# Attention softmax sums: the first 1024 keys summed on ScalarE over the maximum products, one round of ones on TensorE instead of three

**Profiler page.** The page is one execution under the profiler, slowest core; times in us unless marked ns, Lnnn a source line. Parts: engine busy times, 40 slices in busy tenths (PEclk is TensorE's granted clock), DMA queues, the critical chain, the costliest instruction groups (busy, mean ns, idle before and its releaser), DMA issues. The chain is left out here.

```text
span 4811.5 us, 79875 instructions
## 1 busy us (share of the span) xinstructions
PE 4537.0 (94%) x23064; PEld 2716.6 (56%) x23064; DVE 3174.6 (66%) x5606; ACT 2399.4 (50%) x4818; POOL 3344.1 (70%) x1734
## 2 busy tenths in 40 slices
PE   6889999999999999999999999999999759998887
PEld 4546666666666566666666665666666224333655
DVE  4468887787788778878887887888788352221111
ACT  1326666666566666666665665666566420000111
POOL 1339998898899889888988998899889338200111
PEclk9979999999999999999999999999999889999988
DMA  4221110100010010001100100100010231111444
GB/s 154 87 72 43 39 45 24 38 22 24 21 37 23 20 37 23 22 21 37 25 20 19 41 23 20 37 23 23 21 37 19 77 112 46 35 35 60 144 144 116
DMA packets 206438, 224.74 MB, mean 47 GB/s; under 512 B 100221, under 2 KB 116605, under 8 KB 205504
## 3 DMA queue, kind: packets, MB, share of 16 engines
q1 hardware_dynamic: 189584, 195.10, 13.8%
q0 software_dynamic: 14848, 17.12, 1.6%
q10 hardware_dynamic: 1584, 7.47, 0.4%
HBM read 124.31 MB, written 86.07 MB: 44 GB/s over the span
## 5 line engine op out<-in xcount | busy, mean ns | idle before, releaser
L586 POOL TENSOR_TENSOR pool_sum<-pool_sum,probs 128x1024 f32<-128x1024 f32 x1152 | 2755.0, 2391 | 243.7 <-ACT probs L634 151.3
L739 DVE TENSOR_REDUCE chunk_max<-ps_max 128x1 f32<-128x512 f32 x4096 | 2509.4, 682 | 576.7 <-PE ps_max L648 575.7
L634 ACT ACTIVATE probs<-ps_s 128x512 f32<-128x512 f32 x4096 | 2066.6, 624 | 605.7 <-PE ps_s L655 605.5
L655 PE MATMUL ps_s<-q_ext,k_ext 98*128 98x512 f32 x4096 | 1707.4, 417 | 17.3 <-issue 15.9
L648 PE MATMUL ps_max<-k_ext,q_ext 96*128 96x512 f32 x4096 | 1649.3, 405 | 14.5 <-DVE chunk_max L739 9.7
L648 PEld LDWEIGHTS ps_max<-k_ext,q_ext 96*128 96x128 f32 x4096 | 1267.8, 310 | 168.6 <-DVE chunk_max L739 28.0
L655 PEld LDWEIGHTS ps_s<-q_ext,k_ext 98*128 98x128 f32 x4096 | 777.9, 190 | 473.1 <-issue 450.9
L663 PE MATMUL ps_acc<-probs,v_ext 128*32 128x512 f32 x8192 | 990.2, 601 | 1.0 <-ACT probs L634 1.0
L663 PEld LDWEIGHTS ps_acc<-probs,v_ext 128*32 128x32 f32 x8192 | 214.4, 109 | 441.0 <-issue 439.7
L586 POOL TENSOR_TENSOR pool_sum<-probs 128x1024 f32<-128x1024 f32 x128 | 304.0, 2375 | 178.8 <-ACT probs L634 178.6
L676 PE MATMUL ps_s<-probs,v_ext 128*32 128x512 f32 x2560 | 351.3, 592 | 0.0
(11 more groups left out here) (173 smaller groups left out, 2539.6 us busy)
## 6 DMA issues: line engine op xcount, KB each, us to landing
acc_parts<-acc_copy SPq DMA_DIRECT2D x512, 64.0 KB, 2.0
q_ext<-q_part SPq DMA_DIRECT2D x384, 64.0 KB, 1.8
q_part<-early SPq DMA_DIRECT2D x16, 1024.0 KB, 5.6
wg<-in_L_ffn_w_gate_dram SPq DMA_DIRECT2D x16, 704.0 KB, 5.2
wu<-in_L_ffn_w_up_dram SPq DMA_DIRECT2D x16, 704.0 KB, 9.7
x_row<-x SPq DMA_DIRECT2D x34, 256.0 KB, 2.7
xg<-blank SPq DMA_DIRECT2D x16, 529.0 KB, 3.1
slot_rows<-xg SPq DMA_DIRECT2D x16, 529.0 KB, 3.8
```

What stands on the lines that cost most here:

```text
L586: pool.tensor_tensor(pool_sum[n][:, :], before[:, :], probs[i][:, :], ALU.add).then_inc(pool_step, 1)
L634: act.activation(probs[j][:, m * BLK:(m + 1) * BLK], ps_s[:, place_of(kt, first), :], ACT.Exp, scale=SCALE).then_inc(exp_done, 1)
L655: pe.matmul(ps_s[:, place_of(kt, first), :], k_ext[:, kt * P:(kt + 1) * P], q_ext[v][:, :], start=True, stop=True).then_inc(s_done, 1)
L739: ve.tensor_reduce(chunk_max[n][:, i // CHUNKS, i % CHUNKS:i % CHUNKS + 1], ps_max[:, i % 4, :], AX.X, ALU.max).then_inc(max_done, 1)
```

**Timings so far.**

| | before |
|---|---|
| median of 3 runs | 4821.15 us (4818.14 to 4821.82) |
| the profiled execution | 4813.21 us, span 4811.5 us |
| PE busy | 4537.0 us (94%) |
| POOL busy | 3344.1 us (70%) |
| DVE busy | 3174.6 us (66%) |
| ACT busy | 2399.4 us (50%) |
| GpSimd's additions, L586 | 2755.0 + 304.0 us, 1280 instructions |
| VectorE's reductions, L739 | 2509.4 us, 4096 instructions |
| ScalarE's exponentials, L634 | 2066.6 us, 4096 instructions |

**Reference program.**

```python
# T = 4096 tokens, 512 wide; 16 heads of 32 with one shared key and value head
h = layernorm(x) * (1 + ca) + sa
qkv = h @ w_attn                       # 16 query heads, one k, one v
q, k = rotary(q), rotary(k)
scores = q @ k.T * 32 ** -0.5          # per head 4096 x 4096
out = softmax(scores) @ v              # per head 4096 x 32
x = x + ga * (out @ w_out)
h = layernorm(x) * (1 + cb) + sb
x = x + gb * (routed_experts(h, 16 experts, top 4) + shared_expert(h))
```

**Patch.** ScalarE takes the exponentials of the first two chunks of maximum products (1024 keys) straight from their two banks, with the chunks' own maximum as bias, and accumulates them into `first_sum`. It happens once for each of the four query tiles of a unit, at the second pair of every four, after that pair's exponentials. VectorE reduces the two chunks in one instruction. A factor corrects for the difference to the full maximum, and GpSimd multiplies the two. GpSimd now adds the pairs 4 to 14 of `probs`, and the ones sum that and pair 15, in one round, at pair 9 of the next unit. TensorE may write the two banks again only after ScalarE has read them. GpSimd also takes over `scale` from VectorE, and the merges are cut finer and moved.

```diff
-SUM_VISIT = 5
+SUM_VISIT = 9
-POOL_PAIRS = 11
+COUNT_STEP = 5
+POOL_FIRST = 4
+POOL_LAST = 14
+POOL_STEPS = POOL_LAST - POOL_FIRST
+REDUCES = 28
+POOL_SCALES = 5
-MERGES = {(0, 5): (0, 1), (0, 9): (2,), (1, 5): (3,)}
+MERGES = {(0, 5): (0,), (0, 9): (1,), (0, 13): (2,), (1, 1): (4,), (1, 5): (3,)}
...
 # ScalarE
+            def sum_first(u, n, t, moved):
...
+                act.wait_ge(max_done, u * REDUCES + t * (CHUNKS - 1) + 1)
+                act.activation(first_bias[t % 2][:, :], chunk_max[n][:, t, 0:1], ACT.Copy, scale=-SCALE).then_inc(bias_ready, 1)
+                if moved is not None:
+                    act.wait_ge(first_moved[n], 32 * moved)
+                act.wait_ge(bias_ready, u * TPB + t + 1)
+                act.activation(unused[:, :], ps_max[:, 0:2, :].rearrange("p a n -> p (a n)"), ACT.Exp, bias=first_bias[t % 2][:, :],
+                               scale=SCALE, accum_out=first_sum[n][:, t:t + 1]).then_inc(first_summed, 1)
+
+            def find_factor(u, n):
+                act.wait_ge(below_ready, u + 1)
+                act.activation(factor[n][:, :], below[n][:, :], ACT.Exp, scale=SCALE).then_inc(factor_ready, 1)
...
                         act.activation(probs[j][:, m * BLK:(m + 1) * BLK], ps_s[:, place_of(kt, first), :],
                                        ACT.Exp, scale=SCALE).then_inc(exp_done, 1)
+                    ahead, jj = (1, j + LEAD) if j < PAIRS - LEAD else (2, j + LEAD - PAIRS)
+                    if j % GP == VISIT and not (last and s + ahead >= H):
...
+                        sum_first(u + ahead, m, jj // GP, moved)
...
 # TensorE
+            def free_bank(u, i):
...
+                if 0 <= (i - 4) % CHUNKS < 2:
+                    pe.wait_ge(first_summed, u * TPB + (i - 4) // CHUNKS + 1)
+                else:
+                    pe.wait_ge(max_done, u * REDUCES + reduced(i - 4))
...
-                halves = [probs[kt // 2][:, (kt % 2) * BLK:(kt % 2 + 1) * BLK] for kt in range(2 * POOL_PAIRS, KT)]
+                halves = [probs[kt // 2][:, (kt % 2) * BLK:(kt % 2 + 1) * BLK] for kt in range(2 * POOL_LAST + 2, KT)]
...
-                            pe.wait_ge(max_done, (u + 1) * KT + 2 * (j + LEAD) + m - 3)
+                            free_bank(u + ahead, 2 * jj + m)
                             max_product((v + ahead) % HPI, 2 * jj + m)
...
 # VectorE
             def reduce_chunk(n, i):
-                ve.tensor_reduce(chunk_max[n][:, i // CHUNKS, i % CHUNKS:i % CHUNKS + 1], ps_max[:, i % 4, :], AX.X, ALU.max).then_inc(max_done, 1)
+                t, part = i // CHUNKS, i % CHUNKS
+                if part < 2:
+                    ve.tensor_reduce(chunk_max[n][:, t, 0:1], ps_max[:, 0:2, :].rearrange("p a n -> p (a n)"), AX.X, ALU.max).then_inc(max_done, 1)
+                else:
+                    ve.tensor_reduce(chunk_max[n][:, t, part - 1:part], ps_max[:, i % 4, :], AX.X, ALU.max).then_inc(max_done, 1)
...
+                ve.tensor_reduce(below[n][:, :], neg_parts[:, :, 0::2], AX.X, ALU.add).then_inc(below_ready, 1)
...
 # GpSimd
+            def scale_first(group, g, old):
...
+                pool.tensor_tensor(sum_parts[g][:, 4, :], first_parts[g][:, 0, :], first_parts[g][:, 1, :], ALU.mult).then_inc(first_scaled, 1)
+
+            def scale(group, k, projected):
...
+                pool.tensor_tensor(att_t[:, k, :], weighed[:, :], inv_sum[:, :], ALU.mult).then_inc(att_ready, 1)
...
-                for i in range(1, POOL_PAIRS):
-                    pool.wait_ge(exp_done, event(u, 2 * i + 1, first) + 1)
+                for i in range(1, POOL_STEPS + 1):
+                    pool.wait_ge(exp_done, event(u, 2 * (POOL_FIRST + i) + 1, first) + 1)
```

More of the change, by code:

```diff
@@ L433, in attention_phase @@
         q_ext = [sb(f"q_ext{n}", [QX, BLK], F32R) for n in range(HPI)]
-        chunk_max = [sb(f"chunk_max{n}", [P, TPB, CHUNKS]) for n in range(2)]
-        neg_pair = sb("neg_pair", [P, TPB, 2])
+        chunk_max = [sb(f"chunk_max{n}", [P, TPB, CHUNKS - 1]) for n in range(2)]
+        neg_parts = sb("neg_parts", [P, TPB, 3])
+        below = [sb(f"below{n}", [P, TPB]) for n in range(2)]
+        factor = [sb(f"factor{n}", [P, TPB]) for n in range(2)]
+        first_sum = [sb(f"first_sum{n}", [P, TPB]) for n in range(2)]
+        first_bias = [sb(f"first_bias{n}", [P, 1]) for n in range(2)]
+        unused = sb("unused", [P, 2 * BLK])
         max_parts = [sb(f"max_parts{n}", [P, 2, TPB], F32R) for n in range(2)]
@@ L440, in attention_phase @@
         sum_copy = [sb(f"sum_copy{n}", [P, BLK]) for n in range(2)]
-        acc_parts = sb("acc_parts", [P, 4, BLK])
-        sum_parts = sb("sum_parts", [P, 4, BLK // HD])
+        acc_parts = [sb(f"acc_parts{n}", [P, 4, BLK]) for n in range(2)]
+        sum_parts = [sb(f"sum_parts{n}", [P, 5, BLK // HD]) for n in range(2)]
+        first_parts = [sb(f"first_parts{n}", [P, 2, BLK // HD]) for n in range(2)]
         weighed = sb("weighed", [P, BLK])
@@ L465, in attention_phase @@
         inv_stored, inv_spread = sem("inv_stored"), sem("inv_spread")
+        bias_ready, first_summed, below_ready, factor_ready = (sem(n) for n in ("bias_ready", "first_summed", "below_ready", "factor_ready"))
+        first_moved, first_scaled = [sem(f"first_moved{n}") for n in range(2)], sem("first_scaled")
         o_done, x2_ready, vstep = sem("o_done"), sem("x2_ready"), sem("vstep2")
@@ L490, in tail_sum_event, with reduced @@
             return UNITS * EVENTS - 1
+        def reduced(i):
+            return i + 1 if i < 0 else i // CHUNKS * (CHUNKS - 1) + max(1, i % CHUNKS)
         SUM_PLACE = (RING - 1 + SUM_AT) % RING
@@ L534, in spread_inverses, with move_acc, move_sums, move_first @@
                     sp.dma_start(inv_sum[v * HD:(v + 1) * HD, :], inv_rows[v:v + 1, :].broadcast_to([HD, BLK])).then_inc(inv_spread, 16)
-            def finish(u, v, n, copied_sums):
+            def move_acc(u, v, n, g):
                 sp.wait_ge(acc_copied, u + 1)
-                move(acc_copy[n], acc_parts, v, HD, acc_moved[n])
+                move(acc_copy[n], acc_parts[g], v, HD, acc_moved[n])
+            def move_sums(v, n, g, copied_sums):
                 sp.wait_ge(exp_done, copied_sums)
-                move(sum_copy[n], sum_parts, v, 1, sum_moved[n])
+                move(sum_copy[n], sum_parts[g], v, 1, sum_moved[n])
+            def move_first(u, v, n, g):
+                sp.wait_ge(factor_ready, u + 1)
+                for k, src in enumerate((first_sum[n], factor[n])):
+                    sp.dma_start(first_parts[g][v * HD:(v + 1) * HD, k, :], src[:, :]).then_inc(first_moved[n], 16)
             def unit(b, s, first, last):
@@ L549, in unit @@
                         load_queries(u + HPI - 1, before)
-                    finish(u - 1, before, 1 - n, sum_event(u - 1) + 1)
+                    turn_before = (s - 1) // HPI % 2
+                    move_acc(u - 1, before, 1 - n, turn_before)
+                if v == 1 and not (isinstance(u, int) and u == 1):
+                    spread_inverses(b * TURNS + s // HPI)
                 if not (last and s == H - 1):
                     place_maxima(u + 1, (v + 1) % HPI, 1 - n)
-                if v == 0 and not (isinstance(u, int) and u == 0):
-                    spread_inverses(b * TURNS + s // HPI)
+                    move_first(u + 1, (v + 1) % HPI, 1 - n, (s + 1) // HPI % 2)
+                if not first:
+                    move_sums(before, 1 - n, turn_before, sum_event(u - 1) + 1)
                 if isinstance(b, int) and b == 0:
@@ L565, in _ @@
             place_maxima(0, 0, 0)
+            move_first(0, 0, 0, 0)
             sp.dma_start(x_in[:, :, :], x_tiles[:, 0:TPB, :]).then_inc(xin_loaded, 16)
@@ L569, in _ @@
             by_blocks(sp, unit)
-            finish(UNITS - 1, HPI - 1, (UNITS - 1) % 2, tail_sum_event() + 1)
+            move_acc(UNITS - 1, HPI - 1, 1, (TURNS - 1) % 2)
+            move_sums(HPI - 1, 1, (TURNS - 1) % 2, tail_sum_event() + 1)
             spread_inverses(NB * TURNS)
@@ L578, in _ @@
         def _(pool):
-            def unit(b, s, first, last):
-                u, n = b * H + s, s % 2
-                for i in range(1, POOL_PAIRS):
-                    pool.wait_ge(exp_done, event(u, 2 * i + 1, first) + 1)
-                    if i >= 2:
-                        pool.wait_ge(pool_step, u * (POOL_PAIRS - 1) + i - 1)
-                    before = probs[0] if i == 1 else pool_sum[n]
-                    pool.tensor_tensor(pool_sum[n][:, :], before[:, :], probs[i][:, :], ALU.add).then_inc(pool_step, 1)
+            def scale_first(group, g, old):
+                for n in range(2):
+                    pool.wait_ge(first_moved[n], 64 * (group + 1))
+                if old:
+                    pool.wait_ge(sum_merged, group - 1)
+                pool.tensor_tensor(sum_parts[g][:, 4, :], first_parts[g][:, 0, :], first_parts[g][:, 1, :], ALU.mult).then_inc(first_scaled, 1)
+            def scale(group, k, projected):
```

(92 more changed lines are left out.)

2 lines of the change are left out of this document (1 added, 1 removed).

**After the run.** The edit hardly moved the run time (+0.45%).

| | before | after |
|---|---|---|
| median | 4821.82 us (4818.14 to 4822.96, 5 runs) | 4843.51 us (4838.18 to 4846.24, 5 runs) |
| profiled execution, span | 4813.21 us, 4811.5 us | 4840.76 us, 4839.0 us |
| PE busy | 4537.0 us | 4447.3 us |
| ACT busy | 2399.4 us | 3065.9 us |
| DVE busy | 3174.6 us | 3159.2 us |

The ratio is 1.0045, 95% interval 1.003 to 1.0059: slower by 0.45%. TensorE really does less (90 us less busy time), and the kernel is no faster for it.

What follows compares the result with a forecast made beforehand. TensorE was taken to set attention's pace; two rounds of ones fewer would give about 220 us, near 4600 us, but stalls left 0.9 us a unit, 115 us in all: 4710 us, 8 times in 10 between 4615 and 4810 us.

Steps and rivals of the forecast that it cites:

- Two rounds of ones are worth 1.7 to 1.9 us of TensorE a unit, about 220 us in all: TensorE in attention: two rounds of ones fewer per unit; over 128 units, near 4600 us if nothing else moved.
- ScalarE, VectorE and GpSimd still fit under 25.3 us a unit: Attention unit: ScalarE rises from 17 to about 23 us, GpSimd stands at about 24.3 us; both fit under 25.3 us.
- The durations: Per group: exponential of 1024 columns 1.0 us on ScalarE, reduction 1.15 us on VectorE, bias 0.3 us.
- the stall term: TensorE's fourth score waits for ScalarE's first exponential: 0.2 us a group, about 0.6 us more a unit at the split.
- the split of the maxima: VectorE work standing ahead of a double reduction; estimated to add about 0.6 us of stall a unit.
- the forecast's own sum: Stalls take back 1.0 to 1.4 us of the 1.8 us a unit if all comes true; 0.9 us taken as left.
- The rival named: ScalarE's wait for the double reduction blocks scores' exponentials, 2 us and more a unit, 4860 us; no chance of its own.
- all ways to a slower kernel: Whole kernel: slower by over 0.2%, chance 0.13.

**Why the prediction was wrong.**

The main cause, outright: four times a unit ScalarE stands still for VectorE's double reduction (3.6 us a unit), then takes a bias copy and 1024 columns, and only then the exponentials that free TensorE's three banks of scores. A unit is the work for one head and 512 queries, 32 scores in four groups of eight. TensorE loses 1.75 us a unit to that chain and to the copies behind it, where the two removed rounds of ones had given it 1.71 us. With the wait for the reduction taken away (the exponentials, of the same size, read a constant tile) the kernel took 4635.8 us instead of 4843.5 us, and with the wait kept but the 1024 columns cut to 64 it took 4653.2 us; the kernel before took 4821.8 us.

- "Two rounds of ones are worth 1.7 to 1.9 us of TensorE a unit, about 220 us in all": right. The gap between the scores at the ones shrank by 2.57 us and the one at their new place grew by 0.86 us, 1.71 us net. Taking the two rounds out of the kernel before, with nothing else moved, brought its undisturbed units from 25.88 to 24.16 us (whole kernel 4680.9 us, a single run: in the units in which VectorE also merges finished heads TensorE then waited for it).
- "ScalarE, VectorE and GpSimd still fit under 25.3 us a unit": true of their busy time (ScalarE about 22.3 us: 1648 us in 73.8 units), and of no use. ScalarE also waited 3.6 us for VectorE, and only 1.0 us for TensorE, where it had waited 9.9 us before. GpSimd held nothing up inside the units: with the wait for the reduction gone an undisturbed unit ran in 24.2 us with GpSimd's same ten additions.
- The durations: the reduction of 1024 columns took 1.22 us from start to end, the exponential 1.12 us and held ScalarE 1.02 us, the bias took 0.24 us to the next start. I had estimated 1.15, 1.0 and 0.3 us. The 0.504 and 0.61 us of the short ones were read a little high, as an eighth of a string that holds the end of its last one; from start to start they are 0.48 and 0.60 us. On these the sum did not fail. The Trainium skill, in "ScalarE: Activation LUTs", section "What ACT_TABLE_LOAD costs", gives an activation with a column as bias about 280 ns plus 0.833 ns a column; by that, as an estimate from the page, 1024 columns take 1.13 us and 64 columns 0.33 us. The traces agree: 1.12 us, and 0.31 us where it was cut to 64 columns.
- **The step that failed: the stall term, "0.2 us of stall in each group, and about 0.6 us more a unit where the split of the maxima stands ahead", of which the forecast took 0.9 us a unit as lost and 0.9 us as left over.** The stalls took 1.75 us a unit, so nothing of the 1.71 us was left. Part of this was a choice: the forecast's own sum gave 1.0 to 1.4 us lost, and it settled below that, on a middle between the sum and nothing. The rest was left out of the sum. I had the mechanism and counted the length of the chain in a bare group, one with no copy in it, but not what ScalarE does right behind the long exponential in two of the four groups: the copy of the accumulated values and the copy of the sums, 0.5 us each, which had stood in free time before. Those two groups lost 0.71 and 0.75 us, the bare ones 0.14 and 0.15 us. With the exponential cut to 64 columns only in the groups with a copy the kernel took 4714.9 us; only in the bare ones, 4840.0 us. The copies themselves were never taken away; that they are what the two groups have more is read from the timeline, where TensorE's late score starts as the work behind the copy, or the copy, is done.
- The split did stand where the forecast had it: ahead of that double reduction ScalarE waited 1.5 us, against 0.6 to 0.8 us in the other groups. But in the same group TensorE makes its round of ones, 0.86 us, ahead of the next scores, and the group lost 0.75 us, hardly more than the 0.71 us of the group that has a copy and no split. What the split costs by itself no run shows.
- The rival named, that ScalarE's wait blocks the scores by over 0.5 us in every group, 2 us and more a unit, and the kernel ends at 4860 us, came nearest; all ways to a slower kernel had been given 0.13. Two groups lost over 0.5 us, not four, 1.75 us in all, which left the units even; the kernel, at 4843.5 us, is slower mainly by what the rival did not hold, the ends of the phase.
- Left out altogether: the ends of the phase. Ahead of the first unit TensorE stands for the long exponential five times, 1.78 to 2.51 us each; from the first maximum product to the first score the kernel takes 7.7 us longer. Behind the last one GpSimd's additions, which now begin at pair 5, are waited for 8.6 us; from the last score to the next phase the kernel takes 7.8 us longer. These are 15.5 of the 27.5 us by which the profiled executions differ; from the first score to the last they are 3.7 us apart. Another 5.6 us lie in later phases, and 2.7 us ahead of attention; nothing here explains them.

In a kernel with a right result the wait for the reduction stays as long as the bias is the maximum that the reduction finds. Letting ScalarE read the two banks while VectorE reduces them was not tried either: the Trainium skill, in "PSUM — Partial Sum Buffer", section "PSUM bank collisions raise a hardware error", says that two engines must not access one bank of the same partitions at once, two readers included. No run here shows it; the run without the wait read a constant tile in SBUF instead.

**What to carry to other kernels.**

Work moved onto an engine with 37% idle time is not free when it has to wait there for a third engine: ScalarE took its instructions in the program's order, so the wait held up all that stood behind it. Count wait, moved work and what follows it as one block, and set it against how far the fed engine can run ahead (here three banks, some 1.5 us). Cost each place of the schedule by itself, since the same block was nearly free in two groups and dear in the two where a copy followed. And price the first and last pass, where nothing overlaps: here 15.5 us, the larger part of what made the kernel slower.

**What the runs showed of the hardware that was not expected.**

The stops did not add. Shortening the long exponential in the two bare groups gained 3.5 us, within the spread of the runs; in the other two 129 us; in all four 190 us: relief in the groups with a copy showed as a loss of 0.4 to 0.5 us in the bare ones, where 0.15 us had been lost. An accumulating activation brings a second instruction, which reads the accumulator: 191 ns from start to end, of which it held ScalarE about 90 ns (median of 295). And the long exponential took 1149 ns when it read a tile in SBUF as two rows of 512, and 1115 ns from two PSUM banks.
